# Eleven tables by selection for twelve, and a new order of the last two tiles

### What is the reference?

```python
e = jnp.stack([tbl_0[ids[:, 0]], ..., tbl_25[ids[:, 25]]], axis=1)
combined = jnp.concatenate([dense_features[:, None, :], e], axis=1)
interactions = jnp.einsum('bfd,bgd->bfg', combined, combined)
iu, ju = jnp.triu_indices(27, k=1)
h = jnp.concatenate([interactions[:, iu, ju], r_dense_features], axis=1)   # 351 + 128
h = jnp.maximum(h @ W_top1 + b_top1, 0.0)      # 512 wide
h = jnp.maximum(h @ W_top2 + b_top2, 0.0)      # 256 wide
y = h @ W_top3
```

### What does the change do?

`SELECTED` goes from 12 to 11, so that 15 tables are gathered, the last step has one table, and the fourth group of a tile has three tables. At the start the products of the first table stand together (hi, then lo) before those of the second, and the subtractions (`make_lo`) of the first tables stand between the one-hot halves. At the end layer 1 and layer 2 of the third tile, and layer 2 of the second, stand ahead of the fourth tile's last group; 16 idle transposes (`warm_up(WAIT, ...)`) follow; then the four gram units of the fourth tile stand in a row. `w3_bc` moves into the memory of an old ids buffer. ACT's and DVE's orders follow.

```diff
-SELECTED = 12
+SELECTED = 11
+    WAIT = 16
...
     for t in range(1, T - 1):
-        turns += [(t + 1, 0), (t + 1, 1), (t - 1, None), (t + 1, 2), moved(t)] + [(t + 1, q) for q in range(3, NG)]
-    turns += [(T - 2, None), moved(T - 1), (T - 1, 0, None), (T - 1, 1, None)]
+        turns += [(t + 1, 0), (t + 1, 1), (t - 1, None)]
+        turns += [(t + 1, 2), moved(t), (t + 1, 3)] if t < T - 2 else [moved(t), (t + 1, 2), (t, None), (t + 1, 3)]
+    turns += [moved(T - 1), (T - 1, 0, None), (T - 1, 1, None)]
...
-            def warm_up(count):
+            def warm_up(count, idle=banks[:, 4, 0:P]):
                 for _ in range(count):
-                    nc.tensor.transpose(banks[:, 4, 0:P], ident[:], ident[:])
+                    nc.tensor.transpose(idle, ident[:], ident[:])
...
-                for k, part in ((0, 0), (1, 0), (0, 1), (1, 1)):
+                for k, part in ((0, 0), (0, 1), (1, 0), (1, 1)):
...
-            for t in range(1, T):
+            for t in range(1, T - 1):
...
                 gram(t, 3)
-                if t == T - 1:
-                    break
                 if t >= 2:
                     transpose_group(t + 1, 0)
                 transpose_group(t + 1, 1)
                 transpose_hidden(t - 1)
-                transpose_group(t + 1, 2)
+                if t < T - 2:
+                    transpose_group(t + 1, 2)
                 move_picked(t)
                 layer1_dense(t)
-                for q in range(3, NG):
-                    transpose_group(t + 1, q)
+                if t == T - 2:
+                    break
+                transpose_group(t + 1, 3)
                 layer2(t - 1)
+            layer1_hi(T - 2, range(1, NK + 1))
+            layer1_lo(T - 2)
+            layer2(T - 3)
+            transpose_group(T - 1, 2)
             transpose_hidden(T - 2)
+            layer2(T - 2)
+            warm_up(WAIT, l1_ps[:, 0:P])
+            transpose_group(T - 1, 3)
+            for h in range(U):
+                gram(T - 1, h)
             last_layer1_dense()
-            layer2_start(T - 2, l2_ps[:, 0:H2])
             move_picked(T - 1)
-            layer2_hi(T - 2, l2_ps[:, 0:H2])
             last_layer1_hi(0)
             last_layer1_lo(0)
             last_layer1_hi(1)
             last_transpose_hidden(0)
             last_layer1_lo(1)
-            layer2_lo(T - 2, l2_ps[:, 0:H2])
             last_transpose_hidden(1)
...
             make_first_onehots(0)
+            make_lo(0)
             make_first_onehots(1)
-            make_lo(0)
             make_lo(1)
-            for n in range(1, NSTEP):
+            make_lo(2)
+            make_onehots(1, slice(0, 1))
+            make_lo(3)
+            make_onehots(1, slice(1, CHUNKS - 1))
+            for n in range(2, NSTEP):
```

More of the change, by code:

```diff
@@ L154, in dlrm_tower_kernel @@
         w2_lo = sb("w2_lo", [P, C1, H2], f32r)
-        w3_bc = sb("w3_bc", [P, H2])
+        w3_bc = ids_bc_h[0][:].rearrange("p e n -> p (e n)").bitcast(f32)[:, H2:2 * H2]
         b2_bc = ids_bc_h[0][:].rearrange("p e n -> p (e n)").bitcast(f32)[:, 0:H2]
@@ L316, in _ @@
             sp.dma_start(b2_sb[:], b2[0, :].partition_broadcast(2)).then_inc(small_loaded, 16)
-            sp.dma_start(w3_bc[:], w3[0, :].partition_broadcast(P)).then_inc(small_loaded, 16)
+            sp.dma_start(w3_bc, w3[0, :].partition_broadcast(P)).then_inc(small_loaded, 16)
             sp.wait_ge(y_rows_ready, 1)
@@ L368, in select_first @@
                         pe.wait_ge(half_hi_ready, 1)
-                    if (k, part) == (0, 1):
+                    if (k, part) == (1, 0):
                         spread_ids(1)
@@ L794, in _ @@
             make_hi(2)
+            make_hi(3)
             copy_ids(1)
             make_distance(1)
-            make_hi(3)
             for n in range(1, NSTEP):
@@ L843, in _ @@
                 split_hi(t)
+            relu1(T - 2)
             hidden_hi(T - 2)
+            for h in range(U):
+                copy_picked(T - 1, h)
             split_hi(T - 1)
@@ L869, in make_lo, with make_onehots @@
                     lo_ready, 1)
-            def make_onehots(n):
+            def make_onehots(n, chunks=slice(0, CHUNKS - 1)):
                 if n < BY_DMA:
@@ L875, in make_onehots @@
                     dve.wait_ge(ids_landed[n % IB], landed(n))
-                for c in range(CHUNKS - 1):
+                for c in range(CHUNKS - 1)[chunks]:
                     dve.wait_ge(onehot_used, used(n - 1, c))
@@ L945, in finish @@
                     acc = biased
-                nc.vector.scalar_tensor_tensor(h2w3, acc, 0.0, w3_bc[:], ALU.max, ALU.mult,
+                nc.vector.scalar_tensor_tensor(h2w3, acc, 0.0, w3_bc, ALU.max, ALU.mult,
                                                accum_out=y[:, t:t + 1]).then_inc(y_ready, 1)
@@ L1000, in _ @@
                 order_by_sample(t)
-                if t == T - 1:
-                    break
                 hidden_lo(t - 1)
-                copy_turn(t + 1, 2)
+                if t < T - 2:
+                    copy_turn(t + 1, 2)
                 split_lo(t)
-                copy_turn(t + 1, 3)
+                if t < T - 2:
+                    copy_turn(t + 1, 3)
+            finish(T - 3)
+            copy_turn(T - 1, 2)
             hidden_lo(T - 2)
+            copy_turn(T - 1, 3)
+            copy_picked(T - 1, 0)
+            finish(T - 2)
+            for h in range(1, U):
+                copy_picked(T - 1, h)
+            order_by_sample(T - 1)
             split_lo(T - 1)
             hidden_lo(T - 1, 0)
-            finish(T - 2)
             hidden_lo(T - 1, 1)
```

### What did one profiled run look like?

How to read it: one execution, slowest core, us unless ns; L and a number is a source line. 1 busy time by engine, 2 the same in 40 slices (tenths; PEclk the granted TensorE clock), 3 DMA queues, 4 the chain that set the end, 5 groups by cost and what they waited for, 6 DMA issues and landing times.

```text
span 106.4 us, 3418 instructions
## 1 busy us (share of the span) xinstructions
PE 99.4 (93%) x1480; PEld 79.8 (75%) x1480; DVE 69.0 (65%) x123; ACT 58.1 (55%) x86; POOL 66.0 (62%) x63
## 2 busy tenths in 40 slices
PE   4999896999999999999999999999998979999981
PEld 4667583888888888889988877787775867779960
DVE  1699939999999999999101936848331483135152
ACT  1788583795965956999352266645003720152410
POOL 2779887777787777777777877777777700000000
DMA  2999498999999987274431121231212110000000
GB/s 65 300 254 225 83 247 262 237 250 242 280 252 275 234 220 297 49 249 137 97 101 55 49 55 31 55 72 51 54 51 55 49 31 0 6 6 0 0 0 1
DMA packets 6028, 13.25 MB, mean 124 GB/s; under 512 B 1799, under 2 KB 2841, under 8 KB 6014
## 3 DMA queue, kind: packets, MB, share of 16 engines
q1 hardware_dynamic: 3162, 8.50, 29.6%
q0 software_dynamic: 1792, 3.67, 13.4%
q10 hardware_dynamic: 1060, 0.87, 3.8%
HBM read 13.02 MB, written 0.01 MB: 123 GB/s over the span
## 4 chain that ended last, share of the span: by engine, by line
PE 56%; POOL 22%; DVE 8%; issue 8%; DMA 2%; POOLq 1%; DVEq 0%
PE banks L395 28%; POOL rows L335 21%; DVE onehots L888 5%; PE banks L378 4%; PE banks L416 4%; PE banks L457 3%; DMA rows<-in_tbl,ids_sb 2%; PE banks L436 2%; PE banks L356 2%; PE banks L522 2%; PE banks L344 1%; PE banks L530 1%; PE banks L524 1%; PE banks L488 1%; POOLq L105 1%
## 5 line engine op out<-in xcount | busy, mean ns | idle before, releaser
L335 POOL DMA_INDIRECT rows<-in_tbl,ids_sb x56 | 65.2, 1164 | 18.2 <-issue 16.5
L395 PE MATMUL banks<-onehots,tab_hi 125*128 125x512 f32 x64 | 25.3, 395 | 0.8 <-DVE onehots L878 0.8
L395 PE MATMUL banks<-onehots,tab_lo 125*128 125x512 f32 x64 | 25.0, 390 | 0.0
L905 DVE COPY_PREDICATED picked<-second_of,banks 128x112 f32<-128x112 int32 x16 | 4.4, 282 | 18.9 <-ACT picked L750 17.7
L678 ACT ACTIVATE tab_hi<-stage 125x1024 fp32r<-125x1024 f32 (+1 forms) x12 | 12.0, 1020 | 8.5 <-PE banks L395 5.4
L457 PEld LDWEIGHTS banks<-feats 128*27 128x27 f32 x1024 | 11.1, 104 | 6.0 <-DVE picked L905 2.6
L868 DVE TENSOR_TENSOR tab_lo<-stage,tab_hi 125x1024 fp32r<-125x1024 f32 x12 | 14.1, 1215 | 1.8 <-ACT tab_hi L678 1.8
L395 PEld LDWEIGHTS banks<-onehots,tab_hi 125*128 125x128 f32 x64 | 12.0, 188 | 3.6 <-ACT tab_hi L678 1.2
L750 ACT ACTIVATE picked<-banks 128x112 f32<-128x112 f32 x16 | 4.1, 260 | 19.5 <-PE banks L457 19.3
L878 DVE TENSOR_SCALAR onehots<-ids_bc_h,row_of 125x1024 fp32r<-125x1024 int16 x21 | 14.5, 758 | 0.0
L457 PE MATMUL banks<-feats 128*27 128x27 f32 x1024 | 13.7, 192 | 0.7 <-issue 0.5
(11 more groups left out here) (89 smaller groups left out, 149.8 us busy)
## 6 DMA issues: line engine op xcount, KB each, us to landing
stage<-in_tbl SPq DMA_DIRECT2D x11, 448.0 KB
stage<-in_w SPq DMA_DIRECT2D x3, 512.0 KB
rows<-in_tbl,ids_sb POOLq DMA_INDIRECT x56, 4.4
ids_bc_h<-ids_short_rows ACTq DMA_DIRECT2D x6, 128.0 KB, 5.5
stage<-in_tbl SPq DMA_DIRECT2D x11, 52.0 KB
stage<-in_tbl SPq DMA_DIRECT2D x2, 224.0 KB
dense_sb<-in_dense SPq DMA_DIRECT2D x1, 256.0 KB, 7.8
stage<-in_w SPq DMA_DIRECT2D x1, 256.0 KB
```

Of the source, the lines that this page charges most:

```text
L335: nc.gpsimd.indirect_dma_start(out=rows[:, t % RB, m, :], out_offset=None, in_=tables[m], in_offset=bass.IndirectOffsetOnAxis(ap=ids_sb[:, ...
L395: last = nc.tensor.matmul(bank(n, k), tab_part(i, part)[:, c, :], onehots[0:RP, c, k, :], start=(c == 0 and part == 0), stop=(c == CHUNKS ...
```

### How fast was the old version?

| what | before |
|---|---|
| time, median of three runs | 109.12 us (107.65 to 109.51) |
| the profiled execution's own time | 108.23 us |
| its span | 106.4 us |
| PE busy | 99.4 us (93%), 1480 matmuls |
| DVE, ACT busy | 69.0 us, 58.1 us |
| POOL busy | 66.0 us |
| the chain that ended last | PE 56%, POOL 22%, DVE 8%, issue 8%, DMA 2% |
| mean granted clock of PE | 1.0 |

### What was predicted before the run?

GpSimd's gathers were taken to set the pace, with TensorE nearly full. TensorE at the last rows at 94.5 us plus the tail ends at 109.7, 3.3 above the span; less 1.2 for earlier gathers: 111.2 us, range 108.4 to 113.2.

### Did it help?

Slower: a run takes 4.3% more time than it did.

| what | before | after |
|---|---|---|
| time, median of ten runs each | 108.87 us (107.58 to 110.59) | 114.42 us (112.40 to 115.30) |
| ratio, with its 95% interval | | 1.043 (1.033 to 1.053) |
| the profiled execution's own time | 108.23 us | 115.49 us |
| its span | 106.4 us | 113.7 us |

The kernel became slower. The ratio leaves out runs more than 1.5% above the fastest of their kernel; the two medians over all runs stand 1.051 apart, and the profiled execution of the changed kernel is one of its longer ones.

What follows compares the result with a forecast made beforehand.

Steps and rivals of the forecast that it cites:

- was to pay for the four added gathers: End of the kernel: third tile's layers leave the tail, gaining 4.8 us against 5.0 us of gathers, so almost nothing moves.
- four more gathers at 1.25 us each move the last landing: GpSimd's gathers: 60 for 56 add 5.0 us, so the last lands near 91.5 us, where the path feels it.
- TensorE would come to the last rows about three microseconds after they land: Fourth tile's last group: work queued ahead brings TensorE there at 94.5 us, three after the rows landed.
- The stretch from the landing of the fourth tile's second group: TensorE from 82.7 to 94.5 us: transposes, move, dense products, layer 1, two layer 2, short transposes, waits and idle transposes.
- 1.1 + 2.7 + 1.5 + 1.6 + 8.3 us: From TensorE's arrival at the last rows, 94.5 us, to the end at 109.7 us, 3.3 above the span.
- the sum without a pause: Whole kernel: TensorE late at the last rows, then the tail with gram units at 0.67 us each; forecast 111.2 us.
- 1.2 us off for earlier gathers: Gathers under a lighter table load: an estimated deduction of about 1.2 us from the forecast time.
- the plain sum: Gathers: the last landing at 86.46 us plus four gathers, 5.0 us, so near 91.5 us.
- the strongest way to the other side: Lighter loads bring the first thirty gathers to the later pace and idle transposes fill a real wait: 106.5 us.

### Why was the prediction wrong in its size?

The kernel became slower by 4.3% (1.033 to 1.053), 114.4 us for 108.9. The main cause is that the new tail, which was to pay for the four added gathers, costs time itself: in the profiled execution TensorE took the last rows 3.1 us after they had landed, then stood still for 2.36 us in the row of gram units and ran the next 6.8 us at half clock. Put on the old twelve tables by itself, the new tail made the kernel 6.3% slower (1.058 to 1.069); eleven tables with the old tail made it 4.2% slower (1.035 to 1.048). So either part alone is enough for the whole loss, and how the 4.3% divide between them is not shown. Why the two don't add up is argued only: while TensorE is late, a later landing of the last rows costs nothing (the rows of the tile's second group still held it up for 0.90 us), and one table less shortens TensorE's selection.

- That four more gathers at 1.25 us each move the last landing was right: it came 4.2 us later in the profile, and with the old tail, where TensorE waits for it, the table change alone cost 4.2%.
- That TensorE would come to the last rows about three microseconds after they land was right too. The prediction had it there at 94.5 us; it came at 93.8 us, with the rows landed near 90.7 us. The stretch from the landing of the fourth tile's second group was put at 11.8 us (94.5 - 82.7) and measured 11.9 us (93.8 - 81.9). The closeness is in part luck: the terms that the prediction lists for it, with 1.5 us for each layer 2, add up to 12.6 us.
- The step that failed is the rest, "1.1 + 2.7 + 1.5 + 1.6 + 8.3 us" from there to the end: 15.2 us, measured 19.9 us. Four gram units were priced at 2.7 us, the 0.67 us that each took among other work; in a row they took 5.0 us, of which 2.36 us are a pause in the middle of the fourth unit. Behind it the granted clock stood at 0.50, the lower of its two levels (1.2 of 2.4 GHz), and the work behind the row took 14.0 us, some 2.0 us more than the 11.9 us of the same work at full clock in the kernel with spread transposes. The sum had no term for either. Another 0.5 us is the sum's own: it has 11.4 us (1.5 + 1.6 + 8.3) where 11.9 us were measured at full clock.
- The long pause belongs to the row. With the same instructions, and the 16 idle transposes put between the units, it was gone, the clock stayed full, and the ratio fell from 1.043 to 1.026 (1.020 to 1.032); 1.026 of 108.9 us is 111.7 us, close to the 111.2 us that the sum without a pause had forecast. With half of the row's instructions left out it was gone as well, though the copies between the units stayed; and in the changed kernel the copies were over 1.7 us before TensorE went on, so it isn't the wait for a copy. With the idle transposes left out altogether the row paused as before (2.18 us).
- All this fits a shortage of instructions. Pauses with no releaser inside a gram unit stand in all eight profiled kernels, 27 of 0.15 us or more with the long ones, and each ended 2.2 to 2.9 us behind the move of a 16 KB packet on the instruction queue: the 2.36 us pause 2.2 us behind a packet at 96.83 us. In the six kernels with eleven tables the first three fall at the same places in the order, behind the 53rd, 41st and 20th product of their units, whatever comes later. Outside the row they lasted 1.2 us at most; in the row, where nothing slower stands between the short instructions, 2.2 to 2.4 us. The reading stays argued in so far as the record does not say which engine a packet is for, nor when it was asked for.
- The prediction took 1.2 us off for earlier gathers. In the profiled execution they came 0.8 us earlier than the plain sum. Without that deduction the forecast would have been 112.4 us, the lowest of the ten times.
- Taken as the strongest way to the other side was a case where the idle transposes fill a real wait. They fill none: TensorE was late already. What they cost where they stand stays open, since without them the ratio was 1.042 (1.029 to 1.054).

What the half clock is worth beyond the one execution isn't settled. Of twelve executions of the changed kernel on record eight had a mean clock of 0.968 to 0.970, as the profiled one had, and three a mean of 0.985 (112.4 to 113.7 us, the shortest), so that the 2.0 us are the price of the longer ones; but one had a full clock and took 114.42 us all the same. Nor is it settled how the remaining 2.6% divide between gathers, lateness and the idle transposes themselves, which take about 1.75 us of TensorE's time: with the idle transposes left out and the third tile's layer 2 put between the gram units, the kernel took 108.7 to 112.2 us in four runs.

The Trainium skill, "Runtime: NRT & Kernel Launch", section "Instruction fetch mechanics", says that instructions arrive in blocks of 16 KiB, 256 instructions, and that the cost of crossing from block to block is mostly hidden. The trace agrees on the size (11 packets and 0.18 MB on the instruction queue, 16 KB each). If the pauses are such crossings, as is argued above, the 2.2 to 2.4 us measured in a row of 512 short instructions speak against the second half.

### What carries over to other kernels?

Price work by the stretch that it will run in, not by the stretch that it was measured in: four short units of 0.67 us each, measured between long products, took 5.0 us in a row. Moving work ahead of a wait helps only if the engine has idle time there; compare when the rows land with when the engine gets to them, and count what is put in front. When two changes each move a different end of the same wait, time them one at a time.

### What did the runs show of the hardware?

- A row of gram units (64 products and 64 weight loads in 0.67 us each) was interrupted in mid-unit for 2.36, 2.15 and 2.18 us in three kernels, behind 195, 166 and 211 of its products. With 0.55 to 0.65 us of idle transposes behind each of the first three units there was no interruption.
- Shorter interruptions inside a gram unit, up to 1.16 us, stand in every profiled kernel, also where long products lie between the units. There are 27 of 0.15 us or more, with the three long ones, and each ended 2.2 to 2.9 us behind a 16 KB packet on the instruction queue.
- The granted clock fell to 0.50 behind the pause of 2.36 us, and in the kernel with the old tail and eleven tables after a wait of 2.95 us for rows. In the kernel with spread transposes, whose TensorE never stood still that long near the end, it stayed at 1.0 in all four runs.
- GpSimd issued most gathers of the later part 1.25 us apart in every kernel here (0.94 us and a gap of 0.30 us), but the start of the last one in the kernels with 60 gathers varied from 85.5 to 88.7 us, so that a landing moves by some 3 us between executions of nearly the same program.
